# Attention stage: sums woven into the next group's row work, score terms added in PSUM, one-hots on ScalarE

### What does this kernel compute?

```python
proj = (x @ Wp.T).reshape(-1, H, FO)              # H = 8, FO = 32
scores_src = jnp.sum(proj * a_src, axis=-1)
scores_trg = jnp.sum(proj * a_trg, axis=-1)
s = scores_src[src] + scores_trg[trg]
s = jax.nn.leaky_relu(s, negative_slope=0.2)
s = s - jnp.max(s)
exp_s = jnp.exp(s)
denom = jax.ops.segment_sum(exp_s, trg, num_segments=N)
attn = exp_s / (denom[trg] + 1e-16)
weighted = proj[src] * attn[:, :, None]
out = jax.ops.segment_sum(weighted, trg, num_segments=N)
```

### What was edited?

Several things change in `attend`. The one-hots for the sums move from VectorE to ScalarE: 13 operations a group take |j - node| and 4 more take relu(1 - that). The three score terms are no longer added by VectorE, but by three matmuls a chunk that add in PSUM, where there was one matmul; the scores of a group have one PSUM bank instead of two. VectorE's row work of group n+1 (score additions, leaky ReLU, difference, maximum, four row multiplications) is issued alternately with the adds of group n into the tiles. Drains between dependent operations of VectorE become semaphores. The sort begins with the first group, and its two operations (minimum and maximum) have two adds between them. ScalarE works one group less ahead.

```diff
@@ -1132,20 +1132,22 @@
         minus_p = sb("at_minus_p", [P, 1], F32)
         hot_t = sb("at_hot_t", [P, G, 128], BF16)
         zs = sb("at_zs", [128, G, H], F32)
-        own = sb("at_own", [128, G, H], F32)
         diff = sb("at_diff", [128, G, H], F32)
         near = [sb(f"at_near{u}", [P, G, 4 * H], BF16) for u in range(2)]
-        p_f = [ps(f"at_p_f{k}", [128, 512]) for k in range(2)]
+        minus_node = sb("at_minus_node", [128, G], F32)
+        p_f = ps("at_p_f", [128, 512])
         p_a = [ps(f"at_p_a{k}", [128, 512]) for k in range(BANKS)]
+        f = p_f[:, 0:2 * H * G].rearrange("p (g s) -> p g s", g=G)
         s_gath = [sem(f"at_s_gath{u}") for u in range(3)]
         s_wide = [sem(f"at_s_wide{u}") for u in range(2)]
         s_p, s_dist = sem("at_s_p"), sem("at_s_dist")
-        s_near, s_hot, s_hot_t, s_fetch, s_diff, s_exp, s_msg, s_agg, s_acc = (sem("at_" + x) for x in (
-            "s_near", "s_hot", "s_hot_t", "s_fetch", "s_diff", "s_exp", "s_msg", "s_agg", "s_acc"))
+        s_near, s_hot, s_hot_t, s_fetch, s_zs, s_diff, s_exp, s_msg, s_agg, s_acc = (sem("at_" + x) for x in (
+            "s_near", "s_hot", "s_hot_t", "s_fetch", "s_zs", "s_diff", "s_exp", "s_msg", "s_agg", "s_acc"))
         parts = [(q, list(range(4 * q, min(4 * q + 4, G)))) for q in range((G + 3) // 4)]
         NQ = len(parts)
         keys = [sb(f"at_keys{u}", [128, FS], F32) for u in range(2)]
-        s_keys, s_local, s_left = sem("at_s_keys"), sem("at_s_local"), sem("at_s_left")
+        s_keys, s_local, s_left, s_step = sem("at_s_keys"), sem("at_s_local"), sem("at_s_left"), sem("at_s_step")
+        s_minus, s_apart = sem("at_s_minus"), sem("at_s_apart")
         steps = sum(LOCAL)
         with m.block() as block:
             @block.gpsimd
@@ -1187,128 +1189,144 @@
                     act.activation(hot_t[:, :, :].rearrange("p g e -> p (g e)"), wide[n % 2][:, :], ACT.Relu, bias=m.ones[0:P, 0:1],
                                    scale=-1.0).then_inc(s_hot_t, 1)
 
-                def score_rows(n, u):
+                def score_rows(n):
 
                     if n >= 2:
                         act.wait_ge(s_fetch, n - 1)
                     tiles = tiles_of(nc, mybir.EngineType.Activation, m.tile_dst, n)
                     for g in range(G):
-                        act.copy(near[u][:, g, :], m.terms[:, bass.ds(tiles[g], 1), :].rearrange("p o w -> p (o w)")
+                        act.copy(near[n % 2][:, g, :], m.terms[:, bass.ds(tiles[g], 1), :].rearrange("p o w -> p (o w)")
                                  ).then_inc(s_near, 1)
 
+                def one_hot(n):
+
+                    if n >= 1:
+                        act.wait_ge(s_apart, n)
+                    act.activation(minus_node[:, :], node_f[:, n * G:n * G + G], ACT.Copy, scale=-1.0).then_inc(s_minus, 1)
+                    act.wait_ge(s_minus, n + 1)
+                    for q, gs in parts:
+                        if n >= 2:
+                            act.wait_ge(s_agg, (n - 2) * G + gs[-1] + 1)
+                        for g in gs:
+                            ins = act.activation(hot[n % 2][:, g, :], m.count_p[:, :], ACT.Abs, bias=minus_node[:, g:g + 1])
+                    ins.then_inc(s_apart, 1)
+                    act.wait_ge(s_apart, n + 1)
+                    for q, gs in parts:
+                        part = hot[n % 2][:, gs[0]:gs[-1] + 1, :].rearrange("p g j -> p (g j)")
+                        act.activation(part, part, ACT.Relu, bias=m.ones[:, 0:1], scale=-1.0).then_inc(s_hot, 1)
+
                 act.wait_ge(s_p, 1)
-                for n in range(3):
+                for n in range(2):
                     distance(n)
-                    score_rows(n, n % 2)
-                    if n < 2:
-                        one_hot_turned(n)
-
+                    score_rows(n)
+                    one_hot_turned(n)
                 for n in range(NG):
                     act.wait_ge(s_diff, n + 1)
                     act.activation(rows[n % 3][:, :, C:TW], diff[:, :, :], ACT.Exp).then_inc(s_exp, 1)
+                    if 1 <= n < NG - 1:
+                        one_hot_turned(n + 1)
+                    one_hot(n)
                     if n + 2 < NG:
-                        one_hot_turned(n + 2)
-                    if n + 3 < NG:
-                        distance(n + 3)
-                        score_rows(n + 3, (n + 3) % 2)
+                        distance(n + 2)
+                        score_rows(n + 2)
 
             @block.vector
             def _(dve):
-                def one_hot(n, v, gs):
-
-                    k = len(gs)
-                    dve.tensor_tensor(hot[v][:, gs[0]:gs[0] + k, :], m.count_p[:, :].unsqueeze(1).broadcast_to((128, k, P)),
-                                      node_f[:, bass.ds(n * G + gs[0], k)].unsqueeze(2).broadcast_to((128, k, P)),
-                                      ALU.is_equal).then_inc(s_hot, 1)
-
-                for n in range(2):
-                    for q, gs in parts:
-                        one_hot(n, n, gs)
+                def scale_rows(n, q):
+                    gs = parts[q][1]
+                    part = rows[n % 3][:, gs[0]:gs[-1] + 1, :]
+                    dve.tensor_tensor(part[:, :, 0:C].rearrange("p g (h f) -> p g h f", h=H),
+                                      part[:, :, 0:C].rearrange("p g (h f) -> p g h f", h=H),
+                                      part[:, :, C:TW].unsqueeze(3).broadcast_to((128, len(gs), H, D)),
+                                      ALU.mult).then_inc(s_msg, 1)
+
+                def row_work():
+                    for n in range(NG):
+                        if n >= 1:
+                            dve.wait_ge(s_zs, 3 * n)
+                        dve.wait_ge(s_fetch, n + 1)
+                        dve.wait_ge(s_gath[n % 3], (n // 3) * (16 * G) + 16 * G)
+                        dve.tensor_tensor(zs[:, :, :], rows[n % 3][:, :, C:TW], f[:, :, H:2 * H], ALU.add).then_inc(s_zs, 1)
+                        yield
+                        dve.wait_ge(s_zs, 3 * n + 1)
+                        dve.scalar_tensor_tensor(out=zs[:, :, :], in0=zs[:, :, :], scalar=0.2, in1=zs[:, :, :],
+                                                 op0=ALU.mult, op1=ALU.max).then_inc(s_zs, 1)
+                        yield
+                        dve.wait_ge(s_zs, 3 * n + 2)
+                        dve.tensor_tensor(diff[:, :, :], zs[:, :, :], f[:, :, 0:H], ALU.subtract).then_inc(s_diff, 1)
+                        yield
+                        dve.tensor_tensor(smax[:, :], smax[:, :], zs[:, :, :].rearrange("p g h -> p (g h)"), ALU.max
+                                          ).then_inc(s_zs, 1)
+                        yield
+                        dve.wait_ge(s_exp, n + 1)
+                        for q in range(NQ):
+                            scale_rows(n, q)
+                            yield
+
+                def edge_work():
+                    ahead = tiles_of(nc, mybir.EngineType.DVE, m.tile_dst, 0)
+                    for n in range(NG):
+                        tiles = ahead
+                        for g in range(G):
+                            if n * G + g > 0:
+                                dve.wait_ge(s_acc, n * G + g)
+                            dve.wait_ge(s_agg, n * G + g + 1)
+                            row = acc[:, bass.ds(tiles[g], 1), :].rearrange("p o w -> p (o w)")
+                            dve.tensor_tensor(row, row, p_a[(n * G + g) % BANKS][0:P, 0:TW], ALU.add).then_inc(s_acc, 1)
+                            if g == G - 4 and n + 1 < NG:
+                                ahead = tiles_of(nc, mybir.EngineType.DVE, m.tile_dst, n + 1)
+                            yield
 
                 def local_sort():
                     dve.wait_ge(s_keys, 16)
-                    at = 0
+                    at, done = 0, 0
                     for ph in LOCAL:
                         for b in range(ph - 1, -1, -1):
-                            exchange(dve, keys[at], keys[1 - at], 1 << b)
-                            dve.drain()
+                            j = 1 << b
+                            i = keys[at][:, :].rearrange("p (k two j) -> p k two j", two=2, j=j)
+                            o = keys[1 - at][:, :].rearrange("p (k two j) -> p k two j", two=2, j=j)
+                            if done > 0:
+                                dve.wait_ge(s_step, done)
+                            dve.tensor_tensor(o[:, :, 0, :], i[:, :, 0, :], i[:, :, 1, :], ALU.min)
+                            yield
+                            dve.tensor_tensor(o[:, :, 1, :], i[:, :, 0, :], i[:, :, 1, :], ALU.max).then_inc(s_step, 1)
+                            done += 1
                             at = 1 - at
                             if b > 0:
                                 yield
                         c = keys[at]
+                        if ph < 11:
+                            dve.wait_ge(s_step, done)
```

(75 more changed lines are left out.)

### Where does the old version spend its time?

How to read it: one execution, slowest core, us unless ns; L and a number is a source line. 1 busy time by engine, 2 the same in 40 slices (tenths; PEclk the granted TensorE clock), 3 DMA queues, 4 the chain that set the end, 5 groups by cost and what they waited for, 6 DMA issues and landing times. The chain is left out here.

```text
span 7312.8 us, 87370 instructions
## 1 busy us (share of the span) xinstructions
PE 5302.0 (73%) x25217; PEld 3676.0 (50%) x25217; DVE 5146.4 (70%) x11724; ACT 1896.9 (26%) x4599; POOL 3425.1 (47%) x3444
## 2 busy tenths in 40 slices
PE   5887774555545555543989979898899899984992
PEld 2456652333333443331664434444678787773661
DVE  6767777888888877767657677777776676764333
ACT  0334442222222322212414400010222222222220
POOL 0000006777777777750000076666677676755005
PEclk8999996777777777766989989999999999985996
DMA  2100004455455555554713332233333333352223
GB/s 87 41 30 1 1 4 121 124 123 126 123 125 127 134 132 130 130 103 115 201 39 132 133 98 82 84 86 90 89 98 97 95 97 93 100 122 95 64 63 121
DMA packets 368589, 704.52 MB, mean 96 GB/s; under 512 B 62713, under 2 KB 231946, under 8 KB 361099
## 3 DMA queue, kind: packets, MB, share of 16 engines
q0 software_dynamic: 164352, 455.61, 24.5%
q1 hardware_dynamic: 203765, 243.32, 10.0%
HBM read 546.83 MB, written 151.87 MB: 96 GB/s over the span
## 5 line engine op out<-in xcount | busy, mean ns | idle before, releaser
L2091 POOL DMA_INDIRECT ag_rows<-table,row_src x1612 | 1591.0, 987 | 1658.3 <-POOLq L2975 934.4
L1160 POOL DMA_INDIRECT at_rows<-table,row_dst x1612 | 1634.1, 1014 | 491.0 <-issue 448.0
L1326 PE MATMUL at_p_a<-at_rows,at_hot 128*125 128x264 f32 x3224 | 1133.6, 510 | 1000.9 <-issue 980.7
L1326 PEld LDWEIGHTS at_p_a<-at_rows,at_hot 128*125 128x125 f32 x3224 | 706.0, 245 | 1188.4 <-issue 1049.0
L1289 DVE TENSOR_TENSOR acc<-acc,at_p_a 125x264 f32 x1612 | 686.9, 426 | 244.3 <-PE at_p_a L1326 100.9
L2201 DVE TENSOR_TENSOR mo_prod<-mo_far,mo_twice 125x256 f32<-125x256 f32 x1600 | 579.6, 418 | 51.3 <-issue 44.7
L2461 PE MATMUL mo_p_e<-ag_rows,ag_hot 128*125 128x256 f32 x1612 | 464.1, 412 | 148.9 <-DVE acc L2300 82.7
L1112 POOL PARTITION_ALL_REDUCE sb_top<-sb_top x1 | 0.4, 397 | 1104.2 <-DVE sb_top L1083 1104.2
L1276 DVE TENSOR_TENSOR at_rows<-at_rows 128x1024 f32<-128x1024 f32 x496 | 496.5, 1021 | 22.0 <-ACT at_rows L1208 21.7
L2300 DVE TENSOR_TENSOR acc<-acc,mo_p_e 125x256 f32 x806 | 336.5, 418 | 249.2 <-PE mo_p_e L2461 99.2
L2461 PE MATMUL mo_p_m<-ag_rows,ag_hot 128*125 128x256 f32 x1612 | 461.9, 411 | 41.9 <-DVE acc L2300 40.9
(11 more groups left out here) (516 smaller groups left out, 9672.6 us busy)
## 6 DMA issues: line engine op xcount, KB each, us to landing
at_wide<-node_t SPq DMA_DIRECT2D x124, 406.2 KB
moe_in<-ones SPq DMA_DIRECT2D x8, 6272.0 KB, 47.2
table<-rt_row SPq DMA_DIRECT2D x50, 1000.0 KB
at_rows<-table,row_dst POOLq DMA_INDIRECT x1612
ag_rows<-table,row_src POOLq DMA_INDIRECT x1612
acc<-moe_in SPq DMA_DIRECT2D x105, 128.0 KB, 2.1
moe_out<-acc SPq DMA_DIRECT2D x105, 128.0 KB, 1.7
table<-row SPq DMA_DIRECT2D x50, 128.9 KB
```

Source lines behind the costliest of these rows:

```text
L1160: pool.indirect_dma_start(out=rows[n % 3][:, g, :], out_offset=None, in_=m.table0, in_offset=bass.IndirectOffsetOnAxis(ap=row_i[:, n * G + ...
L1326: pe.matmul(p_a[k % BANKS][0:P, 0:TW], hot[n % 2][:, g, :], rows[n % 3][:, g, :], start=True, stop=True).then_inc(s_agg, 1)
L2091: pool.indirect_dma_start(out=rows[:, i % RING, j, :], out_offset=None, in_=m.table1, in_offset=bass.IndirectOffsetOnAxis(ap=row_i[:, 2 * ...
```

### How long did it take before?

| part of the profile | value |
|---|---|
| time, median of 3 runs | 7311.89 us |
| span of the profiled execution | 7312.8 us |
| busy share PE / DVE / ACT / POOL | 73% / 70% / 26% / 47% |
| POOL gathers, L1160, x1612 | 1634.1 us busy, 1014 ns of one, 491.0 us idle before them |
| DVE adds into the tiles, L1289, x1612 | 686.9 us |
| DVE row multiplications, L1276, x496 | 496.5 us |
| DVE one-hots, L1220, x496 | 288.2 us |
| PE sums, L1326, x3224 | 1133.6 us |

### What was expected?

The prediction took GpSimd's gathers to bound at least the attention stage's second half, with VectorE nearly full in the first. It summed 7312 + 51 + 100 - 40 = 7423 us, range 7260 to 7520 us.

### Did it help?

Slower: a run takes 0.58% more time than it did.

The changed kernel takes 7354.65 us (median, 7345.32 to 7372.33) against 7311.88 us for the kernel before, measured beside it: ratio 1.0058, 95% interval 1.0044 to 1.0072. It is slower by some 43 us. The forecast was slower by 111 us.

What follows compares the result with a forecast made beforehand.

Steps and rivals of the forecast that it cites:

- What bounds the stage: Attention stage: GpSimd's gathers set the pace at least in the second half; VectorE, nearly full while sorting, limited the first.
- The mechanism: Attention stage: a gather starting during a long VectorE operation on SBUF alone is held until that operation ends.
- +0.9 us each: Attention groups without sorting: 57 groups rise to about 17.6 us from longer holds in the multiplications, 51 us in all.
- +1.5: Attention groups with sorting: 67 groups rise to 19.0 us through multiplications and split sorting steps, 100 us in all.
- luck of phase: Attention stage: 40 us taken off the added gather stretches for favourable timing.
- The gain on the other side: First half of attention: stretches stay, VectorE no longer limits, 54 us less, 7258 us; chance of faster 0.27.
- The rest: Attention stage: ScalarE, 26% busy, has room for the one-hots, and TensorE for the added small matmuls.
- The direction: Whole kernel: slower, because gather stretches in the attention stage grow; chance of slower 0.66.

### Why was the prediction right in its direction and wrong in its size?

- **What bounds the stage: right for the second half, wrong for the first.** The prediction said that GpSimd's gathers set the pace at least in the second half, and that VectorE, nearly full while it sorted, limited the first. The gathers set it in both. In all six kernels that ran GpSimd's idle time before its gathers is 491 us, 0.30 us each and never over 0.32, also while VectorE sorts. The gathers take 2014 us plus the time that they are held ("hold": what a gather's record takes beyond the undisturbed 0.945 us). VectorE did fall behind them while it sorted (in the kernel before its row work began 5.2 us after the last gather in the seventh group, and 25.4 us after it in the 67th), but the three row buffers took that up.
- **The mechanism: right, and the main cause of the slowdown.** The prediction said that a gather that starts inside a long VectorE operation on SBUF alone is held until that operation ends, and that splitting the sorting steps adds such holds. The runs show both. The change puts two adds between the minimum and the maximum of every sorting step, so each step catches two gathers where it caught one briefly: 74.1 us of hold instead of 6.7. With the two put back together the changed kernel took 7308.9 us where the kernel before took 7324.5, ratio 0.9972, while the changed kernel itself has 1.0058; the kernel before with the two split, and the minimum four adds earlier, took 7394.3 us, ratio 1.0093.
- **The sum, "+0.9 us each" for 57 groups without sorting: this step failed.** Those groups take 16.7 us after as before. The prediction kept the 0.6 us a group that it had for the multiplications before, and added 0.4 us for the second and for the third, from the add of 0.43 us between them. But operations overlap in the record, and the starts are 1.475 us apart; a gather released at the end of one multiplication is followed by the next 1.25 us later, so the hold is 1.475 - 1.25 = 0.22 us, twice. With two adds between them the starts of the first two are 2.05 us apart and the hold is 0.8 us, by the same subtraction, and the kernel took 7519.2 us, ratio 1.0262. And the rest did not stay: in these groups the first multiplication's hold fell from 0.14 to 0.06 us, and the third one's 0.22 stands where there was 0.31. Together the multiplications hold 0.48 us a group before and 0.50 after, not 1.4. VectorE waits for the landing of rows, which is tied to the gathers, so these phases are the same in nearly every group.
- **"+1.5" us for 67 groups with sorting: this failed too.** They rose from 17.5 to 17.9 us. The prediction had 1.4 us of hold in the multiplications and 1.5 in the split sorting steps, against 17.5 - 16.1 = 1.4 in all before. Measured are 0.5 and 1.1, against 1.1 and 0.1 before: the first multiplication had held a gather for 1.0 us in most of these groups, and that went. The 40 us that the prediction took off for luck of phase answer to nothing that a run shows.
- **The gain on the other side: right in sign, not in its reason.** The prediction put it at 54 us at most, since VectorE would no longer limit the first half. With the sort's pair together the gathers are 27 us shorter than before (length 2098.2 against 2124.9), and 16 us of the kernel's time are left of it. This gain is hold as well: 84.1 us against 110.8.
- **Left out: the end of the stage.** Adding the sums of a group between the row steps of the next puts the adds of the last two groups behind the last gather. From the last gather to the stage's reduction it takes 7.4 us more.
- **The rest was small as predicted.** ScalarE's 755 us of one-hots and TensorE's two more score matmuls a chunk fit beside the gathers: the length without holds is 2014.0 us with them and 2014.1 before. With the one-hots back on VectorE in the changed kernel it took 7492.0 us, ratio 1.0228.
- **The direction: right for its reason, with some luck.** The split sorting steps hold 67 us more, as forecast in kind. The multiplications, forecast to hold more, hold 40 us less, by a phase that nobody had worked out. That leaves 28 us of the 43; 7 are the end of the stage, and 7 arise in later stages, without a known cause.

### What carries over to other kernels?

When GpSimd's gathers set the pace, an operation of VectorE costs not its busy time but the gathers that it catches, and this goes by its start relative to theirs: put long operations with both inputs in SBUF directly behind each other, and fill in with operations that read PSUM elsewhere. What moving work off VectorE brings is not its busy time either: the one-hots' 288 us held gathers for 0.5 us in the kernel before, and back on VectorE in the changed order they held them for 72.7. Check with the idle time before the gathers (constant here) and their mean duration (997 to 1128 ns for the same work in six kernels). Holds are locked in phase, so calculate them from start-to-start distances in the timeline, not from an average.

### What was not expected of the hardware?

- One more or one less add between two multiplications moves the kernel by about 2% (ratio 1.0262 against 1.0058): the mean gather took 1031 ns with one add between them and 1128 ns with two.
- The held part of a gather is short and at its start: the one begun at 2003.26 in the changed kernel was still running when the multiplication of 2003.66 began, and took 0.96 us, and those that began within 0.05 us of the recorded start of a one-hot slipped through (235 of them in the kernel before, none over 0.01 us late).
- Even an operation of 0.26 us holds a gather if both its inputs are in SBUF: with the sort's two operations split in the kernel before, the 62 gathers that began 0.05 to 0.10 us into the running maximum were 0.03 to 0.09 us late, and the 120 that began as far into an add from PSUM were at most 0.01 us late.
